# Turning the routing codes of the first two groups later in a transformer block's TensorE program

### Which function is being tuned?

```
x = x + attention(layernorm(x), Wqkv, Wout)        # 16 heads of 16, causal, rotary
sim = similarity of ctx with itself, 256 x 256 per sequence
A = sigmoid(sim) * (sim >= 76th largest of its row)
x = x + (1 - gamma) * layernorm(x) + gamma * 0.5 * (A + A^T)
h = layernorm(x)
scores = sigmoid(h @ gate_w)
group_scores = sum of the 2 largest of (scores + bias) in each of 8 groups of experts
topk_ids = the 6 largest of (scores + bias) inside the 4 best groups
x = x + sum over the 6 of 2.5 * share * expert(h) + shared_expert(h)   # an expert takes at most 48 tokens
```

### Which lines change?

In the common list, P0 stands behind U53, MS3, D3a1, ME3, MT4, D1b2, D3b1, D1c2 and U04 instead of ahead of U53, and P1 behind U44, D22, U54, ME4 and D1b3 instead of ahead of U44. The list also sets the order in which `gen` is used, the place of ScalarE's copies of the codes, and the place of SyncE's write of the group's rows. P is no stage of VectorE's or GpSimd's programs.

```diff
-    F1 D1e1 G7 U23 G4 U33 D21 U43 F1 G5 G2 P0 U53 MS3 G5 N1 D3a1 ME3 MT4 D1b2 F4 D3b1 D1c2 R1 G1 U04 F3 G13 D1d2
-    F1 U14 G2 U24 F3 D1e2 G16 U34 G5 F5 P1 U44 D22 U54 ME4 D1b3 F12 D1c3 D1a3 N2 D3a2 D1d3 R2 D3b2 G10 D1e3 G8 D23 N3 G14 P2 K9 D3a3 D3b3
+    F1 D1e1 G7 U23 G4 U33 D21 U43 F1 G5 G2 U53 MS3 G5 N1 D3a1 ME3 MT4 D1b2 F4 D3b1 D1c2 R1 G1 U04 P0 F3 G13 D1d2
+    F1 U14 G2 U24 F3 D1e2 G16 U34 G5 F5 U44 D22 U54 ME4 D1b3 P1 F12 D1c3 D1a3 N2 D3a2 D1d3 R2 D3b2 G10 D1e3 G8 D23 N3 G14 P2 K9 D3a3 D3b3
```

### Where does the old version spend its time?

The page is one execution under the profiler, slowest core; times in us unless marked ns, Lnnn a source line. Parts: engine busy times, 40 slices in busy tenths (PEclk is TensorE's granted clock), DMA queues, the critical chain, the costliest instruction groups (busy, mean ns, idle before and its releaser), DMA issues. The chain is left out here.

```text
span 310.9 us, 5885 instructions
## 1 busy us (share of the span) xinstructions
PE 233.7 (75%) x2190; PEld 162.4 (52%) x2190; DVE 208.7 (67%) x678; ACT 93.3 (30%) x147; POOL 103.8 (33%) x153
## 2 busy tenths in 40 slices
PE   8881793979798778687664197675549999996992
PEld 3670673777596576576453143332115666653881
DVE  3799999979999989678645699722003336530597
ACT  1463431332445474374550321000002223332000
POOL 2802576723213202102012400277761354553000
PEclk9999599699999999999797557859556999998899
DMA  6509788990439998196169951044440599311996
GB/s 206 186 0 129 99 129 129 120 157 7 66 38 181 385 345 236 52 283 165 44 183 269 267 158 43 2 127 128 127 123 12 192 296 281 115 49 39 330 408 195
DMA packets 31613, 48.99 MB, mean 158 GB/s; under 512 B 4169, under 2 KB 22059, under 8 KB 31586
## 3 DMA queue, kind: packets, MB, share of 16 engines
q1 hardware_dynamic: 29154, 42.84, 55.2%
q0 software_dynamic: 2160, 5.46, 6.1%
q10 hardware_dynamic: 272, 0.33, 0.3%
HBM read 32.15 MB, written 11.40 MB: 140 GB/s over the span
## 5 line engine op out<-in xcount | busy, mean ns | idle before, releaser
L835 ACT ACTIVATE arena<-unit 128x1024 f32<-128x1024 f32 x24 | 24.6, 1025 | 36.9 <-PE unit L513 36.8
L1038 POOL DMA_INDIRECT arena<-token_rows,slot_from x24 | 24.5, 1020 | 28.7 <-DVE slot_from L1378 21.6
L1198 DVE TENSOR_REDUCE arena<-unit 128x4 f32<-128x1024 f32 (+1 forms) x24 | 28.9, 1211 | 5.5 <-PE unit L500 5.5
L1459 DVE TENSOR_TENSOR arena<-arena,unit 128x192 f32<-128x192 f32 (+1 forms) x14 | 4.6, 325 | 41.4 <-ACT arena L895 39.5
L931 POOL TENSOR_SCALAR nmean<-mv 128x2 f32<-128x2 f32 x12 | 2.7, 228 | 85.0 <-issue 43.7
L1087 DVE MAX8 arena<-arena 128x8 f32<-128x256 f32 x80 | 30.6, 414 | 0.4
L513 PE MATMUL unit<-arena 128*128 128x256 bf16 (+1 forms) x128 | 29.2, 248 | 0.0
L1092 DVE MATCH_REPLACE8 arena<-arena 128x256 f32<-128x256 f32 x72 | 28.9, 408 | 0.0
L512 PE MATMUL unit<-arena,identb 128*128 128x128 bf16 x128 | 25.8, 223 | 0.0
L895 ACT ACTIVATE arena<-unit 128x192 f32<-128x192 f32 (+1 forms) x14 | 4.3, 308 | 62.7 <-PE unit L671 33.2
L511 PE MATMUL unit<-arena 96*128 96x128 bf16 (+1 forms) x96 | 22.2, 253 | 0.6 <-ACT arena L835 0.6
(11 more groups left out here) (239 smaller groups left out, 583.1 us busy)
## 6 DMA issues: line engine op xcount, KB each, us to landing
ring<-in_w_gu SPq DMA_DIRECT2D x16, 384.0 KB
expert_rows<-blank SPq DMA_DIRECT2D x8, 768.0 KB, 9.4
arena<-in_w_gu SPq DMA_DIRECT2D x16, 384.0 KB, 8.3
arena<-expert_rows SPq DMA_DIRECT2D x7, 768.0 KB, 9.5
arena<-ring_dn SPq DMA_DIRECT2D x24, 128.0 KB, 4.4
ring_dn<-in_w_dn SPq DMA_DIRECT2D x16, 192.0 KB
arena<-in_w_dn SPq DMA_DIRECT2D x16, 192.0 KB, 9.8
arena<-arena SPq DMA_DIRECT2D x12, 128.0 KB, 6.2
```

The lines of the kernel that those rows point to most:

```text
L835: act_fn(prob[:, n, :], unit_at((key, b)), ACT.Exp, scale=D ** -0.5).then_inc(unit_free((key, b)), 1)
L1038: pool.indirect_dma_start(out=xg[:, i, :], out_offset=None, in_=token_dram, in_offset=bass.IndirectOffsetOnAxis(ap=slot_from[:, i:i + 1], ...
L1198: v.tensor_reduce(nmax[:, t, c * u:c * u + c], unit_at((key, b)).rearrange("p (h k) -> p h k", k=n), axis=AX, op=ALU.max, negate=True).the ...
```

### How long did it take before?

| | |
|---|---|
| time, median of 3 runs | 312.77 us (312.68 to 312.93) |
| time of the profiled execution | 312.97 us |
| its span | 310.9 us |
| PE busy | 233.7 us (75%) |
| DVE busy | 208.7 us (67%) |
| ACT busy | 93.3 us (30%) |
| POOL busy | 103.8 us (33%) |
| waits of TensorE for codes to turn (4 turns, L627) | 17.2 us |
| share of the chain that ended last: PE, DVE | 20%, 12% |

### What happened to the run time?

Faster: a run takes 2.4% less time than it did.

| | before | changed |
|---|---|---|
| median | 312.73 us (309.86 to 313.99, 10 runs) | 307.98 us (303.3 to 309.66, 10 runs) |
| ratio | | 0.9764, 95% interval 0.9705 to 0.9823 |
| span of the profiled execution | 310.9 us | 306.4 us |

The kernel is faster. In medians it gained 4.75 us; by the ratio 0.0236 x 312.73 = 7.4 us, to 305.3 us. The two differ because the changed kernel scatters over 6 us, and the ratio leaves out of it the executions more than 1.5% above its shortest; its profiled execution here, with a span of 306.4 us, is one of the long ones. Timed again on another chip it took 307.86 us (306.02 to 310.54, 4 runs) beside 313.0 us (309.5 to 314.01, 7 runs), ratio 0.9898, interval 0.9788 to 1.0009, which just reaches no gain; the medians there are 5.1 us apart.

What follows compares the result with a forecast made beforehand. No single engine was taken as the limit: TensorE, VectorE and ScalarE pass waits round in fixed orders. Gains of 0.5 + 2.5 + 1.4 = 4.4 us, less 0.4, gave 4.0 us: 308.8 us, range 306.9 to 311.3.

Steps and rivals of the forecast that it cites:

- the first turn: Codes turned behind the score unit: VectorE's 2.3 us wait goes, 1.8 us lost to the shared PSUM bank; net about 0.5 us.
- the second copy: ScalarE's copy ahead of the last input to routing and the last adjacency turn in the same bank: 0.4 us taken off.
- the second turn: VectorE's 2.5 us ahead of the mix of sequence 2 go, and 1.4 of 1.7 us for sequence 3's turned head outputs.
- the 4.4 us: Sum of 0.5, 2.5 and 1.4 us; nearly all reaches the end, since VectorE leads from there to the gathers.

### Why was the prediction right about the waits and wrong about TensorE's clock?

The forecast was a gain of 4.0 us, to 308.8 us with a range of 306.9 to 311.3: 0.5 for the first turn, 2.5 + 1.4 for the second, less 0.4 for the second copy of the codes. By the ratio the changed kernel took 305.3 us, below the range, and by the median of all its runs 307.98, inside it. The steps below are timed from VectorE's residual of sequence 1, the last step ahead of the change. The head average of sequence 3 ends the stretch in which the moved turns act, the residual of sequence 3 ends the stage behind it, and the slot rows are the last step of the lists ahead of the gathers. The changed kernel was traced in a long execution (span 306.4 us) and in a short one (304.7 us).

- **The main cause of the gain** is that TensorE no longer stops at the second code turn, where it stood 2.97 us with a ready score unit behind it. With the second turn alone moved back, the head average of sequence 3 came 4.27 us earlier, of 4.90 with both; with the first alone, 0.60.
- **How much is waiting and how much is clock.** When the old order was kept and TensorE's two stalls were filled with dummy matmuls, its granted clock stayed at 1.00 (its upper level, 2.4 GHz) from 140 to 168 us and VectorE's slot rows came 1.86 us earlier than before; the changed kernel's short execution, with the clock at 1.00 up to 164 us, is another 4.20 us earlier (74.97 against 79.17 us). So of the 6.06 us between one trace before and this one, some 4.2 are hand-overs and 1.9 are clock. The dummy matmuls themselves made the residual of sequence 2 0.5 us later, so 4.2 is, if anything, a little too much and 1.9 too little.
- **The first turn, put at 0.5 us net, was right:** 0.63 us at the residual of sequence 2. The 2.3 us wait of VectorE for the last score unit went, and 1.8 us came back as the wait for the shared bank behind ScalarE's exponential. Putting the turn directly behind its unit instead removed the wait for the bank, but not the loss: ScalarE's copy then held up the next group's input, and the residual came 0.22 us later still.
- **The second turn, put at 2.5 + 1.4 us, was nearly right.** With the first turn, 3.0 forecast and 3.24 measured at the mix of sequence 2, 4.4 forecast and 4.90 at the head average, in the long execution as in the short one. Part of that is clock: filling the stalls alone gave 0.70 us there, and VectorE's wait for the turned head outputs, which the forecast had put down to the order alone, fell by it from 1.74 to 0.95 us.
- **The 0.4 us taken off for the second copy was wrong.** TensorE does wait for that copy, 0.66 us ahead of the last adjacency turn, but the wait isn't passed on: from the head average to the residual of sequence 3 the changed kernel's short execution takes 6.45 us, and the kernel with only the first turn moved, where no copy stands in that stage, 6.44.
- **The step that failed is a term that was missing:** the sum took all durations at the clock of the trace before, counted the stalls only as waits, and let the 4.4 us pass unchanged through the stage behind the head average of sequence 3. That stage took 8.06 us before, with the clock at 0.86 and 0.71 from 160 to 168 us, and 6.45 in the changed kernel's short execution at 1.00: 1.6 us more than the waits give. In its long execution, at 0.61 and 0.53 from 156 to 164 us, it took 9.29 and gave back 1.2. So the gain at the slot rows was 6.06 us in the one and 3.65 in the other, and the ratio goes by the shorter executions. The trace before showed both low stretches.
- **What the change has to do with that clock is shown only in part.** The clock was low right behind the 2.97 us stand at the second turn in both traces that have it (0.66 and 0.84 from 148 to 152 us) and 1.00 there in the six in which that turn was moved or its stall filled; that is worth the 0.70 us above. Behind the 1.80 us stand at the first turn it stayed at 1.00. In the stage further on it isn't tied to the stall: with the first turn alone moved and the 2.97 us stand kept, that stage took 6.44 us at 1.00, and the changed kernel, which stands at neither turn, took 9.29 us once.
- **Luck in the median.** 307.98 us lies 0.8 us from the forecast because the changed kernel's median mixes executions that gained less than 4.0 us up to the slot rows (3.65) and more (6.06); no term of the sum stands for either.
- **Why the time scatters.** The clock in that stage is kept in some executions and lost in others: 6.45 us at 1.00 in one execution of the changed kernel, 9.29 us at 0.61 and 0.53 in another, with the same 35.63 us ahead of it. With 17 small dummy matmuls in TensorE's gaps there, four executions lay between 303.87 and 305.73 us beside 306.02 to 310.54 without them. The Trainium skill, in "TensorE: Matmul & The Clock Gate" (Part 1, "What's actually happening"), states that the window in which the chip watches TensorE's activity runs freely and doesn't start with the kernel, and that the same kernel can so get its clock at different points after its start. The two executions of one program agree with that in the middle of a kernel, though they don't show its cause.
- **What stays open.** The kernel before was traced only once, so whether its stage of 8.06 us is shorter in some of its own executions (309.86 to 313.99 us) isn't known, and with it how much of the 1.6 us belongs to the change. From the slot rows to the first sum of the last stage the traces differ by up to 2.6 us (91.69 us before, 90.16 and 91.23 changed, 89.99 to 92.60 in the other five); no moved stage stands there. So the last 1.3 of the ratio's 7.4 us are not accounted for. SyncE's write of a group's rows moved with its turn in every run and was never moved by itself; in the traces before and changed no engine waits for a transfer between 120 us and the slot rows, so it has no visible part in the 6.06 us.

### What carries over to other kernels?

In an in-order program, put a stage that waits for a slow neighbour behind work that is already ready, as long as its own result is wanted late, as the codes are here: they are read only for the experts' lists. Look for the longest wait of the engine whose later work others need, not of the busiest engine. Ask of each new place who else uses the buffer and what stands ahead of its reader: a copy put behind a long activation holds the bank, one put ahead of a needed activation holds the engine. Price a stall of TensorE as the wait and, where the trace shows the granted clock low behind it, as the slower matmuls too: here that was so behind a stand of 2.97 us and not behind one of 1.80 us. When a time scatters by a per cent, compare the granted clock stage by stage in a short and a long execution before explaining the difference by the edit.

### What did the runs show that was not expected?

- The clock of a stage that was not edited decided 2.84 us between two executions of one program (9.29 against 6.45 us). The first three timings of the kernel before, within 0.25 us of each other, had hinted at no such scatter; ten of them spread over 4.1 us.
- Extra matmuls whose results nobody reads made a tuned kernel faster: 304.97 us against 307.86 in the changed order, and 312.58 against 314.96 in the old one (four executions each with them).
- TensorE was busy nearly alike from 152 to 156 us (2.16 and 2.09 us of 4), and the clock in the 4 us afterwards was 0.61 in one execution of the changed kernel and 1.00 in the other: the busy time of that stretch alone did not tell them apart.
